# A decoder on one core: the four transfers per batch that sort attention sums by channel are issued by GpSimd and no longer by SyncE

## The chip, the core and the metric

The kernel is written for Trainium2 and runs on one core of one chip. A core has five engines that run their own instruction streams in order and meet at semaphores: TensorE (PE in the profile; PEld is its loading of weights), VectorE (DVE), ScalarE (ACT), GpSimd (POOL) and SyncE (SP), which only issues transfers (DMAs). ScalarE and GpSimd can issue transfers as well; all of them are carried out by the core's 16 DMA engines. The metric is the device time of one execution in microseconds (us), as the median of some runs.

## The reference

Two decoder layers on x (16 batches, 112 positions, 256 channels) and a context (16, 375, 256). The first layer has a state-space block, a cross-attention and a layer of routed experts, the second a minimal GRU, a delay attention and soft experts. The change is in the cross-attention, whose reference is, cut to what matters:

```
q = x @ Wq + bq; k, v = split(context @ Wkv + bkv)       # 16 heads of 16 channels
q, k = larope(q), larope(k)                               # rotation by position
scores = einsum('bhqd,bhkd->bhqk', q, k) * 64 ** -0.5
attn = softmax(where(mask, scores, -inf))
out = einsum('bhqk,bhkd->bhqd', attn, v)                  # then heads side by side, @ Wo + bo
```

## The kernel before, in words

**The stage.** The cross-attention is one stage of the program, between two barriers of all engines. Its loop runs over the 16 batches, and in each over 16 heads. Each engine has its own list, written out by hand, of what it does at which head; it follows the list in order, and a step that waits holds all that stands behind it on its engine.

**A head.** TensorE multiplies queries with keys (L1592), VectorE masks the scores and finds their extreme (L1703), ScalarE takes the exponential (L1786), TensorE turns the result over (L1602), and VectorE (L1709) or ScalarE (L1792) copies it out of PSUM. After each fourth head TensorE weighs the values (L1618). The value tiles have a column of ones beside each value, so that one product gives a weighed value and the total of the exponentials, in alternate partitions.

**The sums of a batch.** At head 1 of the next batch ScalarE copies the weighed values and totals of the batch out of PSUM into `o_sb` (`copy_sums`, L1797, semaphore `o_copied`). Four transfers then sort them by channel (`move_sums`): two for the weighed values, into `value_sum`, and two for the totals, into `power_sum`. Each reads 64 partitions (every second one) and in each partition two runs of 112 floats (448 bytes) and writes the same into 64 partitions. At head 12 VectorE takes the reciprocal of the totals (`invert`, L1714), for which it waits for all four (`o_moved`). At the end of its own list for the batch GpSimd multiplies the two (`scale_sums`, L1542, semaphore `o_scaled`); the product is the attention's output for that batch. Both `o_sb` and its sorted copies have two buffers.

**The keys.** In batch b TensorE projects the keys of batch b + 2 (heads 0 to 4, L1571), VectorE rotates them (L1691, heads 2 to 6), and GpSimd adds the products (`sum_keys`, L1517, L1518). The sum is split into three bfloat16 parts: ScalarE casts (L1781, heads 8, 12 and 14), and GpSimd subtracts what was cast (`lessen_keys`, L1523). SyncE stores the parts to DRAM (L1444) and loads them back stacked by head (`load_keys`, L1474, four transfers); the scores of batch b + 2 begin ten heads later, in batch b + 1.

**The queries.** They are made in four groups of four batches (the first in two parts). The first group is done ahead of the loop. In batches 0, 1 and 2 GpSimd turns the queries of one more group (`turn_queries`: four products at L1533, then L1536 and L1537), at the head of its list, ahead of `sum_keys`. ScalarE casts them into three parts at heads 7, 11 and 14 (`cast_queries`, L1817), for which it waits until they are turned, and GpSimd subtracts between the casts (L1527). SyncE stores the parts behind the key stacks (`store_queries`, L1454).

**SyncE's list.** For each batch: `move_sums` of the batch before (it waits for `o_copied`), `load_queries` (it waits for the scores of two batches before it, L1463), the three stores of key parts (each waits for its cast), the four loads of the key stacks, and in the first three batches `store_queries`. After the loop come the last three `move_sums`.

**GpSimd's list.** For each batch: `turn_queries` (batches 0 to 2 only), `sum_keys`, the subtractions, and `scale_sums` of the batch before. After the loop come the last three `scale_sums`. It issues no transfer in this stage; in the routed experts' stage it issues gathers and scatters of rows (L3122, L3128).

Of the kernel before, what the change touches and what calls it, by code (L numbers as in the profile page):

```python
# [24 lines left out]
B, L, D = 16, 112, 256  # L25
# [18 lines left out]
HALF = P // 2  # L44
# [55 lines left out]
def view(region, at, shape):  # L100
    v = region[0:shape[0], at:at + int(np.prod(shape[1:]))]
    if len(shape) == 3:
        return v.rearrange("p (a b) -> p a b", b=shape[2])
    if len(shape) == 4:
        return v.rearrange("p (a b c) -> p a b c", b=shape[2], c=shape[3])
    return v
# [170 lines left out]
class Steps:  # L277
# [9 lines left out]
    def wait(self):  # L287
        self.eng.wait_ge(self.sem, self.base + self.n)
# [19 lines left out]
def after_wait(eng, g):  # L308


    eng.sem_inc(g.waits_passed, 1)
# [966 lines left out]
def cross_attention(k, g, ins):  # L1278
# [12 lines left out]
    with ExitStack() as ctx:  # L1291
# [25 lines left out]
        o_copied, o_moved = k.sem("xattn_o_copied"), k.sems("xattn_o_moved", 2)  # L1317
        inverted, o_scaled = k.sem("xattn_inverted"), k.sem("xattn_o_scaled")
# [5 lines left out]
        with ExitStack() as c2:  # L1324
# [12 lines left out]
            o_sb = view(g.region_small, 0, [P, 2, QUADS, L])  # L1337
            value_sum, power_sum = view(g.region_small, 2 * QUADS * L, [P, 2, DH, L]), view(g.region_small, 2 * (QUADS + DH) * L, [P, 2, DH, L])
# [85 lines left out]
            def copies_of_group(n):  # L1424

                return [b for b in range(B) if b // BPC == GROUPS[n][0] and GROUPS[n][1].start <= b % BPC * L < GROUPS[n][1].stop]
# [9 lines left out]
            @block.sync  # L1436
            def _(sp):
                def store_parts(b, s):

                    wait(sp, ks_loaded[s], KL // 2 * (b - s))  # L1440
                    for n in range(PARTS):
                        sp.wait_ge(k_cast, PARTS * b + n + 1)
                        after_wait(sp, g)
                        sp.dma_start(k_dram[s, DH * n:DH * (n + 1)].rearrange("m p t -> p m t"), part[:, n]).then_inc(k_stored[n], 16)  # L1444

                def store_queries(n):
                    sem = q_first_stored if n == FIRST else q_stored[GROUPS[n][0] % 2]
                    if n == FIRST:
                        sp.wait_ge(q_first_cast, PARTS)
                    else:  # L1450
                        sp.wait_ge(q_cast, PARTS * n)
                    for b in copies_of_group(n):
                        cols = slice(b % BPC * L, (b % BPC + 1) * L)
                        sp.dma_start(q_dram[b].rearrange("n p l -> p n l"), q_part[:, GROUPS[n][0] % 2, :, :, cols].rearrange("p n m l -> p (n m) l")).then_inc(sem, 16)  # L1454

                def load_queries(b, s):

                    wait(sp, s_ready, NHEAD * (b - 1))
                    after_wait(sp, g)
                    at = 0  # L1460
                    for first, last in Q_PARTS:
                        rows = (last - first) * HD
                        sp.dma_start(qs[at:at + rows, s], q_dram[ds(b, 1), DH * first:DH * last].rearrange("b n (i h) l -> (b n i) h l", h=NHEAD)).then_inc(qs_loaded[s], 16)  # L1463
                        at += rows

                def load_keys(b, s):

                    wait(sp, s_ready, NHEAD * (b - 1))
                    after_wait(sp, g)
                    for first, last, at in sorted(K_ROWS, key=lambda rows: rows[1]):  # L1470
                        sp.wait_ge(k_stored[last - 1], 16 * (b + 1))
                        after_wait(sp, g)
                        rows = (last - first) * HD
                        sp.dma_start(ks[at:at + rows, s], k_dram[s, DH * first:DH * last].rearrange("n (i h) t -> (n i) h t", h=NHEAD)).then_inc(ks_loaded[s], 16)  # L1474

                def move_sums(b, s):

                    sp.wait_ge(o_copied, b + 1)
                    wait(sp, o_scaled, b - 1)
                    after_wait(sp, g)  # L1480
                    for e, to in enumerate((value_sum, power_sum)):
                        for n in range(2):
                            sp.dma_start(to[n * HALF:(n + 1) * HALF, s], o_sb[e::2, s, n::2]).then_inc(o_moved[s], 16)

                load_context(sp, 2)
                store_queries(FIRST)
                sp.wait_ge(q_first_stored, 16)
                load_queries(0, 0)
                store_parts(1, 1)
                load_keys(1, 1)  # L1490
                store_queries(OTHERS)
                sp.wait_ge(q_stored[0], 16 * (BPC - 1))
                load_queries(1, 1)
                for b in range(B - 2):
                    if b == 2:
                        sp.wait_ge(q_stored[1], 16 * BPC)
                    if b == 6:
                        sp.wait_ge(q_stored[0], 16 * (2 * BPC - 1))
                    if b == 10:
                        sp.wait_ge(q_stored[1], 16 * 2 * BPC)  # L1500
                    if b > 0:
                        move_sums(b - 1, (b - 1) % 2)
                    load_queries(b + 2, b % 2)
                    store_parts(b + 2, b % 2)
                    load_keys(b + 2, b % 2)
                    if b < NCH - 1:
                        store_queries(OTHERS + 1 + b)
                for b in range(B - 3, B):
                    move_sums(b, b % 2)

            @block.gpsimd
            def _(pool):
                def sum_keys(b):
                    pool.wait_ge(k_read, b + 1)

                    wait(pool, k_cast, PARTS * b)
                    pool.tensor_tensor(key[:, 0], turn[:, 0], turn[:, 2], ALU.subtract)  # L1517
                    pool.tensor_tensor(key[:, 1], turn[:, 1], turn[:, 3], ALU.add).then_inc(k_whole, 1)  # L1518

                def lessen_keys(b, n):  # L1520

                    pool.wait_ge(k_cast, PARTS * b + n + 1)
                    pool.tensor_tensor(key[:], key[:], part[:, n], ALU.subtract).then_inc(k_less, 1)  # L1523

                def lessen_queries(g_no, n):
                    pool.wait_ge(q_cast, PARTS * (g_no - 1) + n + 1)
                    pool.tensor_tensor(query_both(g_no), query_both(g_no), query_part(g_no, n), ALU.subtract).then_inc(q_less, 1)  # L1527

                def turn_queries(g_no):

                    pool.wait_ge(q_kept, g_no - OTHERS)
                    for n, table in enumerate((q_cos, q_sin, q_sin, q_cos)):
                        last = pool.tensor_tensor(by_length(turned_query(g_no, n)), by_length(query(g_no, n // 2)), over_batches(table, g_no), ALU.mult)  # L1533
                    last.then_inc(q_turned, 1)
                    pool.wait_ge(q_turned, g_no - OTHERS)
                    pool.tensor_tensor(query(g_no, 0), turned_query(g_no, 0), turned_query(g_no, 2), ALU.subtract)  # L1536
                    pool.tensor_tensor(query(g_no, 1), turned_query(g_no, 1), turned_query(g_no, 3), ALU.add).then_inc(q_whole, 1)  # L1537

                def scale_sums(b, s):

                    pool.wait_ge(inverted, b + 1)
                    pool.tensor_tensor(merged[:, :, chunk(b, L)], value_sum[:, s], power_sum[:, s], ALU.mult).then_inc(o_scaled, 1)  # L1542

                pool.memset(v[:], 1.0).then_inc(v_filled, 1)
                sum_keys(1)
                pool.wait_ge(q_whole, 2)
                for n in range(PARTS - 1):
                    lessen_keys(1, n)
                    lessen_queries(OTHERS, n)
                for b in range(B - 2):  # L1550
                    if b < NCH - 1:
                        turn_queries(OTHERS + 1 + b)
                    sum_keys(b + 2)
                    for n in range(PARTS - 1):
                        if b < NCH - 1:
                            lessen_queries(OTHERS + 1 + b, n)
                        lessen_keys(b + 2, n)
                    if b > 0:
                        scale_sums(b - 1, (b - 1) % 2)
                for b in range(B - 3, B):  # L1560
                    scale_sums(b, b % 2)

            @block.tensor
# [1966 lines left out]
```

## Time and profile before

| | |
|---|---|
| median of 3 runs | 2045.0 us (2042.35 to 2052.2) |
| the profiled execution's own time | 2048.68 us |
| its span, first to last instruction | 2046.9 us |
| mean granted clock of TensorE | 0.948 |
| busy: TensorE | 1773.0 us, 87% of the span |
| busy: VectorE | 1419.1 us, 69% |
| busy: ScalarE | 1044.8 us, 51% |
| busy: GpSimd | 1003.8 us, 49% |
| cross-attention's batch loop | about from 530 to 830 us |

The profile is of one execution. Busy time counts an engine's instructions, not its waits or the issuing of transfers. The granted clock is a share of full speed: 1.00 is 2.4 GHz, 0.50 is 1.2 GHz. In a timeline each row is an instruction (or some of one kind in a row) in order of start.

### The profile page before, as it was taken

Reading aid. Unit: us, or ns where it says so; the run is one execution under the profiler, and the core shown is the slowest. Engines: PE = TensorE matmul, PEld = TensorE weight load, DVE = VectorE, ACT = ScalarE, POOL = GpSimd, SP = SyncE. Lnnn points to the kernel's source line nnn. Section 1 sums busy time; section 2 is a strip of 40 time slices with the busy share of each in tenths; the row PEclk is TensorE's granted clock in tenths of the full one; section 3 lists DMA queues with packets and bytes.
Section 4 is the critical chain, followed back from the end, with each engine's and each line's share of the span. In section 5 each row is a group of like instructions: output and inputs, shape, how many; then the busy total and the mean of one; then the engine's idle time right before and its main releaser. Section 6 shows DMA issues by size and latency. Waiting matters only on the chain. (4 is left out here: it accounts for less than half of the span.)

```text
span 2046.9 us, 33436 instructions
## 1 busy us (share of the span) xinstructions
PE 1773.0 (87%) x11006; PEld 1109.1 (54%) x11006; DVE 1419.1 (69%) x2635; ACT 1044.8 (51%) x1948; POOL 1003.8 (49%) x756
## 2 busy tenths in 40 slices
PE   7967887889989999787889888888789989999799
PEld 4333444445667777444444444444654656665699
DVE  6779999993577887486555555554565348887893
ACT  4776667661788888336555555555222231114342
POOL 1269989891552321026566666666000009664342
PEclk9979999999999999898989898899899989999899
DMA  2034434334587775311546553632930044344640
GB/s 71 4 118 134 129 118 140 128 99 109 139 188 185 180 181 120 113 54 29 174 155 219 173 164 125 207 85 77 312 109 0 1 139 144 113 144 148 217 139 17
DMA packets 147377, 261.12 MB, mean 128 GB/s; under 512 B 39877, under 2 KB 104038, under 8 KB 144534
## 3 DMA queue, kind: packets, MB, share of 16 engines
q1 hardware_dynamic: 129846, 216.22, 35.6%
q0 software_dynamic: 13824, 37.77, 5.9%
q10 hardware_dynamic: 3536, 4.99, 0.9%
q8 instruction: 90, 1.47, 0.3%
q14 instruction: 81, 0.66, 0.1%
HBM read 205.82 MB, written 49.44 MB: 125 GB/s over the span
## 5 line engine op out<-in xcount | busy, mean ns | idle before, releaser
L3128 POOL DMA_INDIRECT moe_y<-ahead,moe_where x144 | 162.5, 1129 | 128.4 <-DVE ahead L3261 98.6
L3191 PE MATMUL moe_up_ps<-moe_w_tile,ahead 128*64 128x352 f32 x1152 | 211.0, 514 | 3.2 <-ACT moe_w_tile L3335 2.1
L2335 POOL TENSOR_TENSOR soft_power<-soft_logit,soft_high 128x1024 f32<-128x1024 f32 x28 | 66.2, 2363 | 293.2 <-DVE soft_high L2409 292.9
L3335 ACT ACTIVATE moe_w_tile<-moe_w 128x1216 f32 x144 | 175.3, 1219 | 24.0 <-issue 19.8
L3122 POOL DMA_INDIRECT ahead<-moe_tok,moe_where x144 | 143.1, 994 | 56.9 <-issue 43.3
L1786 ACT ACTIVATE xattn_prob<-xattn_sm,xattn_least 112x375 f32<-112x375 f32 x256 | 150.6, 603 | 28.7 <-DVE xattn_least L1703 27.5
L1023 POOL TENSOR_TENSOR mamba_x_state<-mamba_x_state,mamba_cx_all 128x896 f32<-128x896 f32 x64 | 133.7, 2090 | 26.7 <-DVE mamba_x_state L1081 26.7
L1017 POOL TENSOR_TENSOR xn<-mamba_u,mamba_b_all 128x896 f32<-128x896 f32 x64 | 133.6, 2091 | 14.5 <-DMA mamba_b_all<-mamba_b 14.5
L1703 DVE CUSTOM_DVE_ANT_0 xattn_sm<-xattn_s_ps,wide 112x375 f32<-112x375 f32 x256 | 130.1, 539 | 13.0 <-PE xattn_s_ps L1592 9.7
L3191 PEld LDWEIGHTS moe_up_ps<-moe_w_tile,ahead 128*64 128x64 f32 x1152 | 84.0, 150 | 100.6 <-issue 91.1
L1602 PE MATMUL xattn_pt_ps<-ident,xattn_prob 112*125 112x112 f32 x768 | 127.5, 275 | 6.0 <-ACT xattn_pt L1792 3.8
L1602 PEld LDWEIGHTS xattn_pt_ps<-ident,xattn_prob 112*125 112x125 f32 x768 | 114.7, 190 | 32.0 <-issue 14.0
L1081 DVE TENSOR_TENSOR_SCAN mamba_x_state<-xn,mamba_x_in 128x896 f32<-128x896 f32 x64 | 128.7, 2011 | 4.7 <-PE mamba_x_in L1116 4.7
L3255 DVE TENSOR_TENSOR moe_hid<-ahead,moe_up_ps 128x176 f32<-128x176 f32 x144 | 45.7, 333 | 113.6 <-ACT ahead L3341 78.8
L1121 PE MATMUL mamba_y<-mamba_x_state,ident 128*128 128x448 f32 x256 | 108.3, 545 | 16.7 <-POOL mamba_x_state L1023 16.7
L980 ACT ACTIVATE mamba_scaled<-wide,mamba_b_turned 128x256 f32<-128x256 f32 x224 | 95.8, 495 | 48.5 <-PE mamba_x_in L1116 47.5
L3112 DVE COPY moe_w_tile<-moe_w 128x1216 f32 x144 | 109.5, 802 | 11.4 <-issue 11.3
L1121 PE MATMUL mamba_y<-ahead_small,ident 128*128 128x448 f32 x256 | 107.7, 543 | 0.0
L2359 PE MATMUL soft_lg<-soft_phi,xn 128*128 128x512 f32 x224 | 102.7, 602 | 4.4 <-PEq L365 4.4
L1116 PE MATMUL mamba_x_in<-ident,mamba_scaled 128*128 128x128 f32 x448 | 63.0, 282 | 49.4 <-ACT mamba_scaled L980 35.6
L2444 ACT ACTIVATE soft_power<-soft_power 128x1024 f32<-128x1024 f32 x28 | 29.6, 1058 | 149.0 <-POOL soft_power L2335 149.0
L2370 PE MATMUL soft_mix<-soft_tok,soft_share 128*128 128x256 f32 x448 | 101.2, 380 | 2.4 <-POOL soft_share L2340 1.2
(458 smaller groups left out, 4276.8 us busy)
## 6 DMA issues: line engine op xcount, KB each, us to landing
moe_w<-moe_w SPq DMA_DIRECT2D x64, 480.0 KB
soft_w<-soft_w SPq DMA_DIRECT2D x16, 1024.0 KB, 6.5
mamba_b_all<-mamba_b SPq DMA_DIRECT2D x32, 448.0 KB
mamba_cx_all<-mamba_c SPq DMA_DIRECT2D x32, 448.0 KB, 3.9
mamba_cy_all<-mamba_c SPq DMA_DIRECT2D x32, 448.0 KB, 5.0
moe_w_tile<-moe_y SPq DMA_DIRECT2D x14, 1024.0 KB, 7.4
soft_logits<-soft_logit SPq DMA_DIRECT2D x28, 512.0 KB, 2.6
soft_logit<-soft_logits SPq DMA_DIRECT2D x14, 1024.0 KB, 5.3
```

What stands on the lines that cost most here:

```text
L1017: pool.tensor_tensor(y_in[:, j % 2], u[:, c0 + j % 2, tok], b_all[:, n % 2], ALU.mult).then_inc(y_fed, 1)
L1023: pool.tensor_tensor(x_state[:, j % 2], x_state[:, j % 2], cx_all[:, n % 2], ALU.mult).then_inc(x_read, 1)
L1081: dve.tensor_tensor_scan(x_state[:, j % 2], x_decay[:, j % 2], x_in[:, 0:HW], 0.0, ALU.mult, ALU.add).then_inc(x_scanned, 1)
L1121: mm = pe.matmul(y[:, j % 2, w, 0:CW], g.ident[:], src[:, j % 2, w * CW:(w + 1) * CW], start=False, stop=False, skip_group_check=True)
L1602: mm = pe.transpose(turned_probs(h)[:, c], prob[:, h % RING, c * KC:(c + 1) * KC], g.ident[0:L, 0:L])
L1703: dve.tensor_tensor_reduce(sm[:, h % RING], s_ps[0:L, (NHEAD * b + h) % S_RING, 0:S2], mask[:, s], -SCALE, BIG, ALU.add, ALU.min, least[:, ...
L1786: act.activation(prob[:, h % RING], sm[:, h % RING], ACT.Exp, bias=least[:, s, h:h + 1], scale=-1.0).then_inc(p_ready, 1)
L3112: copy(w_tile[:, s, i, n:n + 1].rearrange("p a m -> p (a m)"), w[:, ds(e & (RING - 1), 1)].rearrange("p a m -> p (a m)")).then_inc(w_place ...
L3122: pool.indirect_dma_start(xg[:, 2 * s + i], None, tok_dram, bass.IndirectOffsetOnAxis(ap=where[:, 0, t:t + 1], axis=0)).then_inc(gathered[ ...
L3128: pool.indirect_dma_start(y_dram, bass.IndirectOffsetOnAxis(ap=where[:, 1, t:t + 1], axis=0), y_sb[:, 2 * s + i], None).then_inc(y_stored[ ...
L3191: mm = pe.matmul(up_ps[n * HALF:(n + 1) * HALF, i, 0:2 * I], xT[:, s % 2, at:at + HALF], w_tile[:, s, i, n, h * 2 * I:(h + 1) * 2 * I], st ...
L3335: place_weights = weight_placer(act, 0, lambda to, src: act.activation(to, src, ACT.Copy))
```

## The change

`move_sums` is taken out of SyncE's list and put into GpSimd's. There it stands at the head of a batch's list, ahead of `turn_queries` and `sum_keys`; after the loop each of the last three stands ahead of its `scale_sums`. The transfers, their sizes and semaphores are the same, and so are the two waits, for `o_copied` and for `o_scaled`, now GpSimd's own. (`after_wait`, an increment of a semaphore that nothing waits for, is left out.) VectorE's wait for `o_moved` and ScalarE's are as before.

```diff
                 # SyncE
-                def move_sums(b, s):
-                    sp.wait_ge(o_copied, b + 1)
-                    wait(sp, o_scaled, b - 1)
-                    after_wait(sp, g)
-                    for e, to in enumerate((value_sum, power_sum)):
-                        for n in range(2):
-                            sp.dma_start(to[n * HALF:(n + 1) * HALF, s], o_sb[e::2, s, n::2]).then_inc(o_moved[s], 16)
...
-                    if b > 0:
-                        move_sums(b - 1, (b - 1) % 2)
                     load_queries(b + 2, b % 2)
...
-                for b in range(B - 3, B):
-                    move_sums(b, b % 2)
                 # GpSimd
+                def move_sums(b, s):
+                    pool.wait_ge(o_copied, b + 1)
+                    wait(pool, o_scaled, b - 1)
+                    for e, to in enumerate((value_sum, power_sum)):
+                        for n in range(2):
+                            pool.dma_start(to[n * HALF:(n + 1) * HALF, s], o_sb[e::2, s, n::2]).then_inc(o_moved[s], 16)
...
                 for b in range(B - 2):
+                    if b > 0:
+                        move_sums(b - 1, (b - 1) % 2)
                     if b < NCH - 1:
                         turn_queries(OTHERS + 1 + b)
                     sum_keys(b + 2)
...
                 for b in range(B - 3, B):
+                    move_sums(b, b % 2)
                     scale_sums(b, b % 2)
```

## Rows read from the trace of the kernel before

**Rows 1.** Busy time (and instructions) of each engine from 530 to 830 us.
```profile
core 0: us, PE busy (x) PEld busy (x) DVE busy (x) ACT busy (x) POOL busy (x), PEclk, DMA share, GB/s
530.00:830.00 300.00, 271.31 (x2853) 209.31 (x2853) 232.84 (x711) 248.15 (x516) 107.48 (x96) 0.98 0.71 165
```
**Rows 2.** Waits, 530 to 830 us: who for whom, us, times, longest.
```profile
PE xattn_s_ps L1592 <- DMA xattn_ks<-xattn_k_parts: 6.8, 8, 1.6
...
DVE ahead_small L1714 <- DMA ahead_small<-ahead_small: 9.9, 4, 5.7
```
**Rows 3.** VectorE's timeline (start, us, instruction, [idle before]): reciprocals.
```profile
569.57 1.55 DVE L1714 RECIPROCAL ahead_small<-ahead_small 128x224 f32<-128x224 f32 x1 [1.20 <-DMA ahead_small<-ahead_small]
...
589.40 1.55 DVE L1714 RECIPROCAL ahead_small<-ahead_small 128x224 f32<-128x224 f32 x1 [0.86 <-DMA ahead_small<-ahead_small]
...
609.78 1.55 DVE L1714 RECIPROCAL ahead_small<-ahead_small 128x224 f32<-128x224 f32 x1 [2.16 <-DMA ahead_small<-ahead_small]
...
826.88 1.55 DVE L1714 RECIPROCAL ahead_small<-ahead_small 128x224 f32<-128x224 f32 x1 [5.70 <-DMA ahead_small<-ahead_small]
```
**Rows 4.** TensorE's timeline: the first key projection of batches 1, 2 and 3.
```profile
555.10 0.81 PE L1571 MATMUL xattn_kv_ps<-ahead 128*128 128x375 f32 x2
...
575.27 0.81 PE L1571 MATMUL xattn_kv_ps<-ahead 128*128 128x375 f32 x2
...
595.10 0.81 PE L1571 MATMUL xattn_kv_ps<-xattn_context,ahead 128*128 128x375 f32 x2
```
**Rows 5.** GpSimd's gathers in the experts' stage: all (ns), then two in the timeline.
```profile
L3122 POOL DMA_INDIRECT ahead<-moe_tok,moe_where x144: 942/988/1574, 956.2 to 1411.0; - x144
...
957.74 0.95 POOL L3122 DMA_INDIRECT ahead<-moe_tok,moe_where  x1 [0.31 <-issue]
959.00 0.95 POOL L3122 DMA_INDIRECT ahead<-moe_tok,moe_where  x1 [0.30 <-issue]
```
**Rows 6.** SyncE's timeline: sums in batch 3, key stacks and sums later, last sums.
```profile
604.38 3.68 SPq L1483 DMA_DIRECT2D ahead_small<-ahead_small  x4
...
668.81 5.51 SPq L1474 DMA_DIRECT2D xattn_ks<-xattn_k_parts  x4
674.43 2.58 SPq L1483 DMA_DIRECT2D ahead_small<-ahead_small  x4
...
822.95 2.54 SPq L1483 DMA_DIRECT2D ahead_small<-ahead_small  x4
```
**Rows 7.** GpSimd's timeline: `turn_queries` of batch 1 and a later key sum.
```profile
552.36 4.43 POOL L1533 TENSOR_TENSOR wide<-wide,ahead 128x448 f32<-128x448 f32 x4
...
557.96 1.15 POOL L1537 TENSOR_TENSOR wide<-wide 128x448 f32<-128x448 f32 x1
...
676.52 0.85 POOL L1517 TENSOR_TENSOR xattn_key<-xattn_turn 128x375 f32<-128x375 f32 x1 [9.25 <-DVE xattn_turn L1691]
```
**Rows 8.** ScalarE's timeline: copies of the sums (L1797), first query casts (L1817).
```profile
555.93 0.57 ACT L1797 ACTIVATE ahead_small<-xattn_o_ps 128x448 f32<-128x448 f32 x1
...
562.32 0.94 ACT L1817 ACTIVATE xattn_q_part<-wide 128x896 bf16<-128x896 f32 x1
...
576.12 0.54 ACT L1797 ACTIVATE ahead_small<-xattn_o_ps 128x448 f32<-128x448 f32 x1
...
582.49 0.94 ACT L1817 ACTIVATE xattn_q_part<-wide 128x896 bf16<-128x896 f32 x1
...
670.17 0.54 ACT L1797 ACTIVATE ahead_small<-xattn_o_ps 128x448 f32<-128x448 f32 x1
...
822.31 0.54 ACT L1797 ACTIVATE ahead_small<-xattn_o_ps 128x448 f32<-128x448 f32 x1 [0.98 <-PE xattn_o_ps L1618]
```
**Rows 9.** Stretches of batch 3, columns as in rows 1.
```profile
612.00:614.00 2.00, 1.86 (x12) 1.53 (x15) 1.91 (x7) 2.00 (x5) 0.07 (x1) 0.62 0.39 72
614.00:616.00 2.00, 2.00 (x28) 1.67 (x29) 0.62 (x4) 2.00 (x6) 0.00 (x0) 0.52 0.89 252
```
**Rows 10.** The stretch in which the last four transfers run, columns as in rows 1.
```profile
824.00:827.00 3.00, 0.00 (x0) 0.00 (x0) 0.12 (x1) 0.00 (x0) 0.00 (x0) 0.52 0.28 77
```
**Rows 11.** TensorE's timeline: the transpose released by the gather issued at 957.74.
```profile
960.52 0.69 PE L3169 MATMUL moe_x_ps<-ident,ahead 128*128 128x128 f32 x2 [0.60 <-DMA ahead<-moe_tok,moe_where]
```

## The prediction

> **What bounds the kernel now.** I read the busy time of the cross-attention's batch loop first: a stretch of 300 us in which TensorE is busy for 271.3, ScalarE for 248.2, VectorE for 232.8 and GpSimd for 107.5 [rows 1]. TensorE has little room, ScalarE some, and GpSimd looks two thirds idle; that average hides the first batches. Next the waits in the same stretch [rows 2]: TensorE stood 6.8 us in eight waits for key stacks, and VectorE 9.9 us in four waits for the moved sums. Where those four are is told by VectorE's timeline [rows 3]: 1.20, 0.86 and 2.16 us ahead of the reciprocals of batches 1, 2 and 3 (4.22 together), and 5.70 at the end of the stage. The first three are what the change can take away: in these batches SyncE also stores query parts ahead of `move_sums`, so the four transfers go out late. In the later batches the reciprocal doesn't wait.
>
> Such a wait passes on in full. The first key projection of batches 1, 2 and 3 begins at 555.10, 575.27 and 595.10 [rows 4]: batch 1 takes 20.17 us, batch 2 19.83, a difference of 0.34, which is just that between their waits (1.20 and 0.86). So a stall of an engine that works in order in this loop is priced at its length.
>
> **The four issues on GpSimd.** The trace has no plain transfer issued by GpSimd. The nearest rows are its indirect gathers of 128 rows: 0.95 us each and 0.30 idle behind, one every 1.26 us, with 942 to 1574 ns over all 144 [rows 5]. A transfer of `move_sums` also has 128 pieces (64 partitions, two runs of 448 bytes). SyncE pays 2.54 us for the same four [rows 6]. So four issues cost GpSimd from 2.5 us (SyncE's price) to 7.5 (the longest gather with its gap, 4 x 1.87); I take the value of the gathers, 4 x 1.26 = 5.0, as there too it is GpSimd that writes the pieces.
>
> **Batches 1 and 2: the term that decides.** In the new order GpSimd first waits for ScalarE's copy of the sums, then issues, and only then runs `turn_queries`, whose result ScalarE needs at head 7 (`cast_queries`). Before, GpSimd turned the queries of batch 1 from 552.36 to 559.11 (six instructions, 6.75 us) [rows 7], well ahead of the cast at 562.32 [rows 8]. Now the copy ends at 556.50 [rows 8]; 0.1 later (as SyncE's issue follows the copy at the end of the stage [rows 6, 8]) the issues begin, take 5.0, and the turning ends at 556.6 + 5.0 + 6.75 = 568.35. ScalarE stands at its cast for 6.0 us, and with it its exponentials, behind which TensorE's transposes and VectorE's score reads are queued. In batch 2 the copy ends at 576.66, the turning at 588.5, and the cast was at 582.49 [rows 8]: again 6.0. Bounds by the issue price: 3.6 each at 2.5 us, 8.5 each at 7.5. Batch 3 has no queries to turn, so its issues have only the keys behind them.
>
> Against this stand the three waits of VectorE that go. In batch 3 SyncE issued the four transfers from 604.38 to 608.06 [rows 6], and the reciprocal waited until 609.78; on GpSimd only the copy, early in the batch at head 1, is ahead of them, and the reciprocal comes at head 12. That is -4.22 [rows 3].
>
> **TensorE's clock.** In batch 3, behind the 2.16 us wait, the granted clock was 0.62 and 0.52 for 4 us, in which TensorE was busy for 3.86 [rows 9], so at or near its lower level of 1.2 GHz: 4 us gave 2 x 0.62 + 2 x 0.52 = 2.28 us of work at full clock, a loss of 1.7. That drop goes with its wait. Two stalls of 6 us come in its place, so I count two drops and one less: +1.7 (from -1.7, if the clock holds in both, to +3.4).
>
> **Batches 4 to 13: mostly hidden.** GpSimd was idle there until VectorE had turned the next keys. The copy of the sums ends at 670.71 [rows 8] and the key sum starts at 676.52 [rows 7]: 5.8 us of cover for 5.1 of issues. If that cover is gone, each us over 5.8 delays the first key cast of ScalarE, once per batch (eleven of them from batch 3 on). At 5.0 the cost is nothing; at 7.5 it is 11 x 1.8 = 20 us.
>
> **The queue.** On SyncE the four transfers are issued behind the key stacks (the stacks are issued from 668.81, the sums from 674.43 [rows 6]), and what SyncE does next, `load_queries`, waits for TensorE's scores anyway, so freeing SyncE of 2.6 us per batch moves no store or load of keys that is late. What sets a key stack's arrival is the last cast, its store, and then the load: `move_sums` is no link of it. The change of time in this chain therefore lies between -6.8 us (all eight waits go [rows 2]) and +0.84 for each of eleven batches, since the four transfers kept all 16 DMA engines busy for 3.00 x 0.28 = 0.84 us when alone [rows 10], and now run beside the stacks and no longer behind them. Only the last of the four is issued after the last stack; I take 0.1 us for each of the waiting batches, +1.
>
> On this the Trainium skill has a rule, in "DMA: Bandwidth & Descriptors", section "Issuing engines are not separate DMA queues": transfers started from several engines end up interleaved on the same 16 DMA engines, and a second issuer saves only the issuing time. By it nothing of the 6.8 us comes back; by the most hopeful reading of the rows all of it would, and the sum would be 8 us lower.
>
> **The end of the stage.** The last copy ends at 822.85, SyncE issues from 822.95 and VectorE is released at 826.88 [rows 3, 6, 8]. From GpSimd the last of the four starts 3 x 1.26 later, at 826.72. A gather that started at 957.74 released TensorE at 960.52, 2.78 later [rows 5, 11]. So the reciprocal starts at 829.5: +2.6 (0 at SyncE's price, +5.1 at the longest gather's), with nothing beside it.
>
> **Sum.** 6.0 + 6.0 - 4.2 + 1.7 + 1.0 + 2.6 = +13.1 us on the profiled execution's 2048.68 (span 2046.9). The median of the runs shown is 2045.0, 3.7 below it; I put the sum on the median: 2058.
>
> **The rivals.** *The issue is as cheap on GpSimd as on SyncE.* For it: the same count of pieces and no indices to read. Against it: the gathers' steady 0.95. At 2.5 us: 3.6 + 3.6 - 4.2 + 1.7 = +4.7 without the end: 2050, no change that can be told.
>
> *VectorE holds GpSimd off while it issues.* Each issue is as long as the longest gather: 8.5 + 8.5 - 4.2 + 1.7 + 1 + 5.1 + 20 = +41, 2086. It decides if the issues often come out over 1.45 us, the price at which the cover of 5.8 is used up. Against it: half of the 144 gathers took 988 ns or less while VectorE worked beside them [rows 5]. In the Trainium skill, "SBUF — State Buffer", section "SBUF: two separate sides", stands the rule behind it: a transfer issued by GpSimd is starved of its descriptors while VectorE runs a copy in a two-port mode.
>
> *The issue runs beside GpSimd's arithmetic* (the faster side): the place is `turn_queries`, which then starts 1.2 us (four gaps of 0.30) behind the copy. Each stall is 2.2 us, too short to be sure of a clock drop: 4.4 - 4.2 - 1.7, and 1.3 less at the end: -2.8, 2042; if the key waits go too, 2035. It decides if the turning starts less than about 2.5 us behind the copy. For it speaks only that a gather's data move after its instruction has ended; against it, that the gathers never overlap one another [rows 5].
>
> **How the numbers follow.** Forecast 0.60, cheap issue 0.20, VectorE's hold 0.10, side by side 0.10. The forecast's own spread is 2051 to 2066 (one clock drop more or less, key chain -6.8 to +4). The range reaches down to the cheap issue and into the side-by-side case, and part of the way to the hold: 2044 to 2074. About 0.5%, 10 us, can be told from no change here. Slower than 2055: most of the forecast and all of the hold, 0.60. Faster than 2035: 0.06, half of the side-by-side case. The rest, 0.34, between.
>
> **What would show it.** In the changed kernel's timeline: GpSimd's four issues right behind the copy in each batch, near 5 us in sum; `turn_queries` of batches 1 and 2 behind them; ScalarE idle for some 6 us ahead of two query casts, with TensorE's clock down behind each; no wait of VectorE ahead of the reciprocals of batches 1 to 3; the key sum of later batches still released by VectorE; the last reciprocal 6.7 us behind the last copy. TensorE's waits for key stacks stay near 7 us. The prediction is wrong if the query casts don't wait, or if the key waits vanish or double.

## The result, and the profile after

The changed kernel took 2072.2 us (median of 10 runs, 2066.65 to 2079.72) against 2046.82 of the kernel before beside it (10 runs): a ratio of 1.0126, 95% interval 1.0106 to 1.0146, that is 25.4 us slower. The forecast was 2058, slower, in a range of 2044 to 2074. Direction and range hold the result, but the loss forecast was 13 us, half of what came. The missing half sits in two places: the key stacks, a term that the forecast put at 1.0 us, and a wait at the end of the stage that was in none of its terms. The range reached so far up for VectorE's hold on GpSimd, which did not come; that it still holds the result is luck. A run of the same program on another chip gave 1.0124 (1.0078 to 1.017).

The profiled execution of the changed kernel took 2069.98 us of its own time (span 2068.2, mean granted clock 0.946), 21.3 more than that of before. First the batch loop, columns as in [rows 1]:

```profile
530.00:850.00 320.00, 276.48 (x2852) 214.17 (x2852) 235.06 (x711) 249.31 (x516) 147.63 (x160) 0.95 0.66 155
```

TensorE's work is the same, the stretch is 20 us longer. GpSimd has 40 us more, its 64 issues. The waits in that stretch, as in [rows 2]:

```profile
PE xattn_s_ps L1590 <- DMA xattn_ks<-xattn_k_parts: 14.0, 10, 2.6
...
ACT xattn_q_part L1815 <- POOL wide L1524: 7.5, 2, 3.9
DVE ahead_small L1712 <- DMA ahead_small<-ahead_small: 5.7, 1, 5.7
```

The reader is to see three things: TensorE's wait for key stacks went from 6.8 to 14.0 us; ScalarE has a new wait, on `turn_queries`, in two batches; VectorE's wait for moved sums is down to the one at the end, so the three of batches 1 to 3 are gone as meant. Now the timeline: copies of the sums by ScalarE (L1795), GpSimd's issues (L1532), the query cast (L1815), SyncE's issue of the key stacks (L1474), the end.

```profile
556.30 0.57 ACT L1795 ACTIVATE ahead_small<-xattn_o_ps 128x448 f32<-128x448 f32 x1
557.18 2.73 POOL L1532 DMA_DIRECT2D ahead_small<-ahead_small  x4 [4.40 <-ACT ahead_small L1795]
...
566.68 0.95 ACT L1815 ACTIVATE xattn_q_part<-wide 128x896 bf16<-128x896 f32 x1 [3.89 <-POOL wide L1524]
568.12 0.94 PE L1600 MATMUL xattn_pt_ps<-ident,xattn_prob 112*125 112x112 f32 x3 [4.28 <-ACT xattn_pt L1790]
...
624.99 0.54 ACT L1795 ACTIVATE ahead_small<-xattn_o_ps 128x448 f32<-128x448 f32 x1
...
665.00 3.90 SPq L1474 DMA_DIRECT2D xattn_ks<-xattn_k_parts  x4
...
667.20 2.47 POOL L1532 DMA_DIRECT2D ahead_small<-ahead_small  x4 [3.73 <-ACT ahead_small L1795]
672.88 0.84 POOL L1504 TENSOR_TENSOR xattn_key<-xattn_turn 128x375 f32<-128x375 f32 x1 [3.21 <-DVE xattn_turn L1689]
...
840.09 0.54 ACT L1795 ACTIVATE ahead_small<-xattn_o_ps 128x448 f32<-128x448 f32 x1 [0.98 <-PE xattn_o_ps L1616]
840.92 2.47 POOL L1532 DMA_DIRECT2D ahead_small<-ahead_small  x4 [1.58 <-ACT ahead_small L1795]
844.70 1.55 DVE L1712 RECIPROCAL ahead_small<-ahead_small 128x224 f32<-128x224 f32 x1 [5.73 <-DMA ahead_small<-ahead_small]
846.34 0.65 POOL L1537 TENSOR_TENSOR wide<-ahead_small 128x224 f32<-128x224 f32 x1 [2.95 <-DVE ahead_small L1712]
852.54 0.39 SPq L228 DMA_DIRECT2D ahead_small<-moe_gate_w  x1
```

Four issues take 2.47 us (2.73 in the first row), not 5.0. The query cast still waits 3.89 us, and TensorE stands for 4.28. The last line is the first work of the next stage: it starts 5.55 us behind the end of GpSimd's last product (846.99), and the profile shows no instruction of any engine between. Before, the same two rows were these, 0.30 apart; the first line is the copy at which batches 1 to 3 end:

```profile
615.49 0.55 ACT L1797 ACTIVATE ahead_small<-xattn_o_ps 128x448 f32<-128x448 f32 x1
...
828.51 0.66 POOL L1542 TENSOR_TENSOR wide<-ahead_small 128x224 f32<-128x224 f32 x1 [6.96 <-DVE ahead_small L1714]
829.47 0.40 SPq L228 DMA_DIRECT2D ahead_small<-moe_gate_w  x1
```

And the clock around the stall of batch 1, then behind that of batch 2, stretches of 2 us, columns as in [rows 1]:

```profile
564.00:566.00 2.00, 0.00 (x0) 0.00 (x0) 0.01 (x2) 0.00 (x0) 1.92 (x3) 0.79 1.23 227
566.00:568.00 2.00, 0.00 (x0) 0.00 (x0) 0.00 (x0) 1.32 (x3) 2.00 (x3) 0.50 1.13 170
568.00:570.00 2.00, 1.88 (x6) 1.61 (x7) 0.83 (x2) 2.00 (x5) 2.00 (x2) 0.50 0.05 8
570.00:572.00 2.00, 2.00 (x8) 1.69 (x8) 0.69 (x4) 1.57 (x5) 1.67 (x2) 0.50 0.30 86
572.00:574.00 2.00, 2.00 (x35) 1.60 (x33) 1.50 (x2) 2.00 (x5) 1.19 (x1) 1.00 0.92 240
...
594.00:596.00 2.00, 2.00 (x9) 1.70 (x8) 1.01 (x4) 2.00 (x5) 2.00 (x2) 0.50 0.03 4
596.00:598.00 2.00, 2.00 (x9) 1.69 (x8) 0.52 (x2) 1.57 (x4) 1.22 (x1) 0.50 0.55 156
598.00:600.00 2.00, 2.00 (x23) 1.58 (x26) 1.70 (x2) 1.23 (x4) 1.65 (x1) 0.67 0.69 174
```

In batch 1 TensorE stood, the granted clock fell to 0.50 (1.2 GHz), and TensorE worked 3.88 us at that level, in which 1.9 us of work at full clock were lost. In batch 2 it worked 6.00 us at 0.50 to 0.67, some 2.7 lost.

The copies of the sums cut the stage into pieces that both kernels have, and [rows 8] hold the first and last of before:

| stretch, profiled executions | before, us | after, us | change | forecast |
|---|---|---|---|---|
| up to the first copy (555.93, 556.30) | | | +0.4 | 0 |
| batches 1 to 3, first to fourth copy | 59.56 | 68.69 | +9.1 | +9.5 |
| batches 4 on, fourth to last copy | 206.82 | 215.10 | +8.3 | +1.0 |
| last copy to the next stage's first work | 7.16 | 12.45 | +5.3 | +2.6 |
| rest of the program | | | -1.8 | 0 |
| together | | | +21.3 | +13.1 |

### The profile page after: what moved, and what is told of

The parts are those of the page before. It is cut to its first block and busy times, and to the rows that moved or that the text cites. A ratio compares the mean times of both kernels' runs of the same rounds, so it can differ in the third digit from the quotient of the medians.

```text
span 2068.2 us, 33432 instructions
## 1 busy us (share of the span) xinstructions
PE 1777.2 (86%) x11006; PEld 1112.7 (54%) x11006; DVE 1421.8 (69%) x2635; ACT 1047.3 (51%) x1948; POOL 1043.7 (50%) x820
## 5 line engine op out<-in xcount | busy, mean ns | idle before, releaser
L1600 PE MATMUL xattn_pt_ps<-ident,xattn_prob 112*125 112x112 f32 x768 | 129.4, 278 | 13.3 <-ACT xattn_pt L1790 11.5
L1701 DVE CUSTOM_DVE_ANT_0 xattn_sm<-xattn_s_ps,wide 112x375 f32<-112x375 f32 x256 | 130.3, 539 | 13.6 <-PE xattn_s_ps L1590 9.7
L1590 PE MATMUL xattn_s_ps<-xattn_ks,xattn_qs 128*112 128x375 bf16 x256 | 88.1, 345 | 20.6 <-DMA xattn_ks<-xattn_k_parts 14.0
```

The source lines that it names most:

```text
L1600: mm = pe.transpose(turned_probs(h)[:, c], prob[:, h % RING, c * KC:(c + 1) * KC], g.ident[0:L, 0:L])
L1701: dve.tensor_tensor_reduce(sm[:, h % RING], s_ps[0:L, (NHEAD * b + h) % S_RING, 0:S2], mask[:, s], -SCALE, BIG, ALU.add, ALU.min, least[:, ...
```

## The experiments

Each has the ratio to the kernel before on the same chip, with its 95% interval, since the chips differ (medians of before from 2046.8 to 2060.9 us). The other columns are from one profiled execution each: batches 1 to 3 and batches 4 on as in the table above, TensorE's waits for key stacks, and the gap between GpSimd's last product and the next stage.

| kernel | ratio | batches 1-3 | 4 on | key waits | gap |
|---|---|---|---|---|---|
| before | 1 | 59.6 | 206.8 | 6.8 | 0.30 |
| changed | 1.0126 (1.0106 to 1.0146) | 68.7 | 215.1 | 14.0 | 5.55 |
| after_again | 1.0124 (1.0078 to 1.017) | 72.3 | 215.3 | 15.4 | 5.55 |
| e1_behind_turn | 1.0084 (1.0055 to 1.0113) | 56.0 | 222.7 | 21.5 | 5.55 |
| e1_again | 1.0051 (1.0028 to 1.0074) | 55.1 | 222.4 | 17.5 | 5.55 |
| e2_last_on_sync | 1.0166 (1.0131 to 1.0202) | 68.7 | 221.8 | 18.7 | 4.89 |
| e3_one_load_on_gpsimd | 1.0001 (0.9981 to 1.0021) | 62.2 | 212.7 | 10.5 | 0.40 |
| e4_sync_ahead | 0.9984 (0.9964 to 1.0004) | 55.8 | 206.0 | 8.2 | 0.30 |
| e4_again | 0.9974 (0.9956 to 0.9992) | 55.1 | 206.3 | 8.0 | 0.29 |
| e5_first_half | 1.0020 (0.9996 to 1.0044) | 55.1 | 211.0 | 11.2 | 2.94 |
| e6_one_row | 0.9989 (0.9971 to 1.0008) | 55.1 | 201.5 | 2.5 | 5.54 |
| e7_after_key_stacks | 1.0118 (1.0092 to 1.0144) | 61.9 | 230.8 | 11.5 | 0.31 |
| e8_scalar_issues | 1.0252 (1.0215 to 1.0288) | 68.2 | 259.3 | 0 | 0.30 |
| e9_behind_key_sum | 1.0036 (1.0016 to 1.0055) | 59.4 | 211.2 | 8.7 | 5.55 |

**The stall of batches 1 and 2.** The transfers go one place later in GpSimd's list:

```diff
                 for b in range(B - 2):
-                    if b > 0:
-                        move_sums(b - 1, (b - 1) % 2)
                     if b < NCH - 1:
                         turn_queries(OTHERS + 1 + b)
+                    if b > 0:
+                        move_sums(b - 1, (b - 1) % 2)
                     sum_keys(b + 2)
```

> The changed kernel with the four transfers one place later in GpSimd's list: behind turn_queries, still ahead of sum_keys. Theory: the wait for ScalarE's copy at the head of the list held turn_queries back, ScalarE's first query cast waited for it (3.9 and 3.6 us in batches 1 and 2), TensorE stood for 4.3 and 4.0 us and then ran two or three slices of 2 us at half clock. Then batches 1 and 2 fall from 25.8 and 25.5 us back to 19 to 20 us each, the casts wait for GpSimd under 0.5 us, and the time falls by 11 to 13 us to about 2060 us. The waits for key stacks (14.0 us) and the idle 5.5 us at the end of the stage stay, since neither hangs on this order. Rival: the long batches come from the transfers themselves or from later key sums; then batches 1 and 2 stay above 23 us and the time above 2068 us.

The three batches took 18.9, 18.9 and 18.2 us, no query cast waited for GpSimd, and some 8 us of the 25 came back (ratio 1.0126 to 1.0084, each on its own chip). Run again:

> GpSimd's transfers behind turn_queries once more, on one chip with the next kernel: batches 1 to 3 of 18.9, 18.9 and 17.3 to 18.2 us, waits for key stacks of 14 to 21 us, a gap of 5.55 us at the end.

```profile
556.57 0.55 ACT L1795 ACTIVATE ahead_small<-xattn_o_ps 128x448 f32<-128x448 f32 x1
...
611.64 0.54 ACT L1795 ACTIVATE ahead_small<-xattn_o_ps 128x448 f32<-128x448 f32 x1
```

Three batches in 55.07 us (18.90, 18.88, 17.29; before the change 20.19, 19.83, 19.54). By the two ratios (1.0084 and 1.0051) 8 to 15 us came back, around the 11 to 13 expected. In two of the stretches of batch 1 shown above, TensorE now works through at full clock:

```profile
566.00:568.00 2.00, 2.00 (x24) 1.46 (x26) 1.45 (x4) 2.00 (x5) 2.00 (x2) 1.00 1.19 216
568.00:570.00 2.00, 2.00 (x33) 1.60 (x22) 1.79 (x4) 2.00 (x5) 1.51 (x2) 1.00 0.82 236
```

So the stall and its clock cost 68.69 - 55.07 = 13.6 us, and the three waits that the change does away with were worth 59.56 - 55.07 = 4.5 us (1.29, 0.95 and 2.25 by batch). The waits for key stacks and the gap stay, as expected; the waits are even longer. From batch 4 on the order of the work is the changed kernel's, so the 215 to 223 us of the changed kernel, after_again, e1 (both runs) and e2 show the spread of one order; all of them lie above the 206 to 213 us of before, e3 and e4, in which SyncE issues. The nearest pair is 2.4 us apart (215.1 and 212.7); on one chip after_again and e4_again are 9.0 apart.

**The gap at the end.** In e2 SyncE issues the transfers of batches 14 and 15, on semaphores of their own (GpSimd's list first, then the end of SyncE's):

```diff
                 for b in range(B - 3, B):
-                    move_sums(b, b % 2)
+                    if b == B - 3:
+                        move_sums(b, b % 2)
                     scale_sums(b, b % 2)
...
+                for b in range(B - 2, B):
+                    move_sums(b, b % 2)
```

> The changed kernel, but the transfers of the last two batches (14 and 15) are issued by SyncE; those of batches 0 to 13 stay with GpSimd. Theory: the 5.5 us between GpSimd's last product and the first work of the next stage is the stage's end waiting for GpSimd's own transfer queue, whose last transfers were issued 6 us before. Then with GpSimd's last transfer some 27 us older the gap falls to 0.3 us, as before the change, and the time by 5 us to about 2067 us. Rival: any transfer of GpSimd in the stage makes its end wait, however old: the gap stays at 5 to 6 us and the time at 2072 us. Second rival: the gap belongs to the product that reads what the transfers wrote; then it shrinks with the issue moved, but the wait of VectorE's last reciprocal grows by as much, and the time stays.

In e3 the kernel before lets GpSimd issue one load of a context (TensorE's wait for it is left out here):

```diff
-                load_context(sp, 2)
...
+                pool.dma_start(context_of(2), ins["ctxT"][ds(2, 1)].rearrange("b (h p) t -> p (b h) t", p=P)).then_inc(third_loaded, 16)
                 pool.memset(v[:], 1.0).then_inc(v_filled, 1)
```

> The kernel before, with one single transfer of GpSimd added to the stage: the load of batch 2's context at the stage's start, some 300 us ahead of its end, is issued by GpSimd in place of SyncE. All sums move in SyncE's list as before. If any transfer of GpSimd in a stage makes the stage's end wait, the gap between GpSimd's last product and the next stage's first work goes from 0.3 to 5 or 6 us, and the time from 2047 to 2052 us. If only transfers that are recent do, the gap stays at 0.3 us and the time at 2047 us.

The timeline of e2, then that of e3:

```profile
854.37 0.66 POOL L1548 TENSOR_TENSOR wide<-ahead_small 128x224 f32<-128x224 f32 x1 [6.94 <-DVE ahead_small L1727]
...
859.92 0.40 SPq L228 DMA_DIRECT2D ahead_small<-moe_gate_w  x1
```

```profile
838.23 0.66 POOL L1541 TENSOR_TENSOR wide<-ahead_small 128x224 f32<-128x224 f32 x1 [6.96 <-DVE ahead_small L1717]
...
839.29 0.40 SPq L228 DMA_DIRECT2D ahead_small<-moe_gate_w  x1
```

Neither theory of e2 fits: the gap is neither 0.3 nor 5.55 but 4.89, though GpSimd's last transfer is now 31 us old at the product (issued until 823.11). Nor is it any transfer at all: with one it is 0.40. 0 transfers give 0.30, 1 gives 0.40, 56 give 4.89 and 64 give 5.55, a line of 82 ns for each. That e2 as a whole came out slower than the changed kernel is not explained by this; its waits for key stacks were 18.7 us and its interval overlaps that of the changed kernel. Two runs more test the line, and the key stacks with it.

**What holds up the key stacks.** In e5 GpSimd issues the transfers of batches 0 to 7, behind `turn_queries`, and SyncE the others (GpSimd's list first, then SyncE's; the latter's transfers have semaphores of their own):

```diff
+                    if 0 < b <= 8:
+                        move_sums(b - 1, (b - 1) % 2)
...
+                    if b > 8:
+                        move_sums(b - 1, (b - 1) % 2)
```

> GpSimd issues the transfers of batches 0 to 7 only (32 of them, behind turn_queries); SyncE issues those of batches 8 to 15 as before the change. On the gap at the end of the stage: the runs so far fit 0.3 us plus 82 ns for each transfer that GpSimd issued in the stage (64 give 5.55, 56 give 4.89, 1 gives 0.40), so 32 give 2.9 us. Rival: it goes by the age of the last one; that is now over 100 us, and the gap is near 0.4 us. On the key stacks: if GpSimd's transfers, which set out 3 to 6 us sooner than SyncE's, run beside the key stacks' loads and hold them up, batches 9 to 14 take what they took before the change (17.3 to 18.7 us, 0.3 to 1.0 us of waits each) and only batches 3 to 8 take longer (18 to 21 us). Rival: the waits come from a delay that the early batches carry along, or from the chip's state; then both halves look alike. Time by the first theories: 5 us of gap go to 2.6, half of some 8 us of key waits goes, so some 7 us below the kernel with all 64 behind turn_queries, 2055 to 2060 us.

Key stacks and end in e5's timeline:

```profile
626.42 0.37 PE L1602 MATMUL xattn_s_ps<-xattn_ks,xattn_qs 128*112 128x375 bf16 x1 [3.07 <-DMA xattn_ks<-xattn_k_parts]
...
701.88 0.37 PE L1602 MATMUL xattn_s_ps<-xattn_ks,xattn_qs 128*112 128x375 bf16 x1 [1.63 <-DMA xattn_ks<-xattn_k_parts]
...
753.89 0.37 PE L1602 MATMUL xattn_s_ps<-xattn_ks,xattn_qs 128*112 128x375 bf16 x1 [0.29 <-DMA xattn_ks<-xattn_k_parts]
...
831.31 0.66 POOL L1550 TENSOR_TENSOR wide<-ahead_small 128x224 f32<-128x224 f32 x1 [6.95 <-DVE ahead_small L1727]
...
834.91 0.40 SPq L228 DMA_DIRECT2D ahead_small<-moe_gate_w  x1
```

The gap is 2.94: the line's 2.9, though the last of GpSimd's transfers is 137 us old. The waits for key stacks are 8.6 us in five waits up to 701.88, while GpSimd issues, and 2.6 us in four waits behind it, where SyncE does. One execution holds both halves, so no difference of chips stands between them. Nor do later batches wait less by themselves: in the two runs of e1, where GpSimd issues throughout, the waits up to 705 us and behind it are 12.5 and 9.0 us, and 9.1 and 8.4.

In e6 GpSimd issues all of them behind `turn_queries`, but nearly no bytes: from batch 2 on each transfer leaves out 63 of its 64 partitions, so this kernel does not compute the attention.

```diff
+                            rows = HALF if b < 2 else 1
-                            pool.dma_start(to[n * HALF:(n + 1) * HALF, s], o_sb[e::2, s, n::2]).then_inc(o_moved[s], 16)
+                            pool.dma_start(to[n * HALF:n * HALF + rows, s], o_sb[e:e + 2 * rows - 1:2, s, n::2]).then_inc(o_moved[s], 16)
```

> All 64 transfers issued by GpSimd behind turn_queries, but from batch 2 on each moves one partition's row pair of 896 bytes instead of 64 of them (the other rows keep what batches 0 and 1 left, so the sums are not the reference's). If the bytes in flight beside the key stacks' loads hold these up, the waits for key stacks fall from 14 to 21 us to 7 to 10 us, as with SyncE's moves or less. If it is GpSimd's queue as such, or the order of the engines' work, they stay at 14 us or more. The gap at the end of the stage: 5.5 us if it counts transfers (64), under 1.2 us if it counts what the transfers are split into (8 full ones and 56 of one row).

Of e6 the waits (530 to 860 us), then the timeline of its end:

```profile
PE xattn_s_ps L1591 <- DMA xattn_ks<-xattn_k_parts: 2.5, 5, 0.8
```

```profile
820.11 0.66 POOL L1538 TENSOR_TENSOR wide<-ahead_small 128x224 f32<-128x224 f32 x1 [2.72 <-DVE ahead_small L1713]
...
826.31 0.39 SPq L228 DMA_DIRECT2D ahead_small<-moe_gate_w  x1
```

Without the bytes the waits are 2.5 us, less than half of SyncE's, and batches 4 on take 201.5. The issues themselves still cost 2.05 us for four. So the bytes beside the key stacks' loads make TensorE wait, not GpSimd's issuing. The loads themselves say the same: the median time from issue to landing of those of 375 KB is 6.1 us before, 6.5 in the changed kernel and 6.0 in e6. And the gap is 5.54 with 64 transfers of hardly any size: it counts transfers, not what they are split into.

> The changed kernel itself once more, so that the next two have it on their own chip: 1.0 to 1.5% over the kernel before, waits for key stacks of 14 us or more, a gap of 5.55 us at the end of the stage. If its waits for key stacks come out at 7 to 10 us here, their doubling in the first profile was chance.

The changed kernel on the same chip as e5 and e6: the doubled waits are no chance (15.4 us).

**Early start, or GpSimd's queue?** In the changed kernel the transfers set out from 667.20 to 669.67, while SyncE issues the four key stacks from 665.00 to 668.90; before, SyncE's came behind the stacks [rows 6]. Two runs move the start. e9 leaves the transfers with GpSimd and lets them set out later:

```diff
                     sum_keys(b + 2)
+                    if b > 0:
+                        move_sums(b - 1, (b - 1) % 2)
...
-                        if h == 12 and precedes(b):
+                        if h == 15 and precedes(b):
                             invert(b - 1, 1 - s)
```

> GpSimd's transfers one place later still, behind the two instructions that sum the next keys, so that they set out some 8 us behind ScalarE's copy instead of 1, when the next batch's key stacks have nearly landed; VectorE's reciprocal goes from head 12 to head 15 so that it does not wait for them. If it is the bytes beside the key stacks' loads that cost, the waits for key stacks fall from 14 to 21 us to 10 or less, and the time falls by some 8 us against the kernel with the transfers behind turn_queries. Rival: the transfers now meet the store of the key parts and the loads of queries, and GpSimd's next subtraction stands 2.5 us behind them, so that the second key part is cast and stored late: the waits for key stacks stay at 14 us or more and the time within 3 us or above.

The waits of e9 (530 to 850 us):

```profile
PE xattn_s_ps L1590 <- DMA xattn_ks<-xattn_k_parts: 8.7, 7, 1.9
...
ACT xattn_q_part L1815 <- POOL wide L1514: 3.0, 2, 1.6
```

From 17.5 to 8.7 us, about what SyncE's transfers leave, and 211.2 us for batches 4 on. Of the rival one part came too: in batches 1 and 2 the query cast now waits 3.0 us for GpSimd's subtraction behind the issues, which takes 4.3 us back in batches 1 to 3. The net gain on one chip was 3 us (ratios 1.0051 and 1.0036, whose intervals overlap), not 8. So the start is enough to explain the waits; GpSimd's queue need not be blamed.

e8 sends the transfers as early from ScalarE, in `copy_sums`, and none from SyncE or GpSimd:

```diff
                     act.activation(o_sb[:, s], o_ps[:, 0:QUADS * L].rearrange("p (r l) -> p r l", l=L), ACT.Copy).then_inc(o_copied, 1)
+                    act.wait_ge(o_copied, b + 1)
+                    wait(act, o_scaled, b - 1)
+                    for e, to in enumerate((value_sum, power_sum)):
+                        for n in range(2):
+                            act.dma_start(to[n * HALF:(n + 1) * HALF, s], o_sb[e::2, s, n::2]).then_inc(o_moved[s], 16)
```

> The kernel before with the four transfers issued by ScalarE, right behind its own copy of the sums, and none by SyncE or GpSimd. They set out as early as GpSimd's did and beside the key stacks' loads, but in ScalarE's queue. If the early start beside the key stacks is what counts, the waits for key stacks are 12 us or more here too; if it is GpSimd's queue that counts, they stay at 7 to 10 us. No transfer of GpSimd is in the stage, so the gap at its end is 0.3 us, and the query casts wait for nothing. The price: ScalarE stands for its own copy (about 0.5 us) and for four issues (1.3 to 2.5 us) in every batch; if it has no room for 3 us, a batch grows by that much, 2055 to 2090 us; if it has, 2045 to 2052 us.

```profile
715.24 4.24 ACTq L1789 DMA_DIRECT2D ahead_small<-ahead_small  x4
719.58 0.61 ACT L1773 ACTIVATE xattn_prob<-xattn_sm,xattn_least 112x375 f32<-112x375 f32 x1 [4.37 <-issue]
```

ScalarE's timeline shows the price: 4.24 us for the four, in which its exponentials stand. A single issue is no dearer there (632 ns in the median of 64), but the second of these four stands for 2.13 us. Every batch grew to 20 to 23 us, and with that much slack TensorE never waited for a key stack. On early start against queue these waits say nothing, and the loads don't settle it: those of 375 KB took 6.5 us to land, as in the changed kernel, the one of 562.5 KB 5.6 us (5.9 in the changed kernel, 5.7 before).

**Two other orders on SyncE.** e4 changes the kernel before only in batches 1 to 3; e7 does the same and, in every batch, waits for the key stacks too. First the edit of e4:

```diff
-                    if b > 0:
+                    if b >= NCH:
                         move_sums(b - 1, (b - 1) % 2)
...
                     if b < NCH - 1:
+                        move_sums(b, b % 2)
                         store_queries(OTHERS + 1 + b)
```

> The kernel before, with nothing given to GpSimd: in batches 1 to 3 SyncE's list has the four transfers ahead of the store of the next query group, not behind it. Theory: the three waits of VectorE's reciprocal (1.20, 0.86 and 2.16 us) came from that store alone, so they go, with the 1 us of low clock that batch 3 paid behind them: 4 to 5 us less, about 2042 us. Rival: the transfers now run beside the last key stacks, which land later by what the transfers take; the waits for key stacks in batches 1 to 4 grow by 1 us a batch, and the time stays within 2 us of 2047.

> SyncE's transfers ahead of the store of the next query group in batches 1 to 3, as once before, now beside the two other orders: 2 to 4 us under the kernel before.

The three waits of VectorE are gone, batches 1 to 3 take 55.1 to 55.8 us as with GpSimd's best order, and the key waits grow by about 1 us in all. 0.16 and 0.26% faster; the second interval excludes no change, the first doesn't. It is the one order with correct sums that beat the kernel before, by 3 to 5 us. The edit that e7 adds:

```diff
                     sp.wait_ge(o_copied, b + 1)
+                    if b + 2 < B:
+                        sp.wait_ge(ks_loaded[s], KL * (b // 2 + 2))
```

> The kernel before with SyncE's transfers ahead of the store of the next query group in batches 1 to 3, and with one wait more ahead of them: until the next batch's key stacks have landed. If the bytes of the transfers beside the key stacks' loads make TensorE wait (2.5 us in the stage with hardly any bytes, 7 to 10 with SyncE's, 14 to 21 with GpSimd's), the waits fall towards 2.5 us. The transfers then set out some 5 us later, and land close to VectorE's reciprocal at head 12, so that may wait 0 to 1 us a batch; the query load and the key parts' store behind them in SyncE's list start about 1 us later. Theory: the gain outweighs that, 2038 to 2043 us. Rival: SyncE's list is what delays now: the key parts are stored late, the next key stacks land late, waits for key stacks of 10 us or more and 2047 to 2055 us.

The waits of e7 (530 to 850 us):

```profile
DVE ahead_small L1717 <- DMA ahead_small<-ahead_small: 18.6, 12, 3.0
...
PE xattn_s_ps L1595 <- DMA xattn_ks<-xattn_k_parts: 11.5, 7, 2.9
```

The rival was right, and its price too low: VectorE waits for the later sums, some 1.5 us in each of 12 batches, and the waits for key stacks are 11.5 us. That SyncE's next stores, which go out behind the transfers, make the key stacks late is the rival's reading; no run sets it apart.

## Why the prediction missed, step by step

- **What the change takes away**: the waits held, the clock did not. Waits of 4.2 us and 1.7 us for the clock of batch 3 were put down, 5.9 together; the runs show 4.5. Batch 3 shrank by 2.25 us for a wait of 2.16, so hardly any of the 1.7 was there to gain: [rows 9] show ScalarE busy for all 4.00 us of the low clock, so TensorE's slower work need not have held anything up.
- **Price of an issue: wrong.** Taken from the indirect gathers [rows 5] as 5.0 us for four, it is 2.47 (614 ns each in the median, 852 at the most), SyncE's price [rows 6] and the lower bound. The cheap-issue rival had this step right: its stalls of 3.6 us each came out as 3.89 and 3.6.
- **Place of the stall** right, **size** wrong twice. ScalarE waited 7.5 us where 12 were forecast, and TensorE lost 1.9 and 2.7 us of work to the clock where two drops of 1.7 were. If all of that delayed the loop, which no run shows by itself, it makes 7.5 + 4.6 = 12.1 of the 13.6 us shown by e1_again; the rest stays open. For stalls and two drops 15.4 had been forecast. That batches 1 to 3 came out at +9.1 for a forecast +9.5 is luck: the cost was 1.8 too high and the gain 1.4 too high.
- **Cover in batches 4 to 13** right: the key sum still waits 3.06 to 3.21 us for VectorE in all ten.
- **The queue: wrong, and the largest miss**, +1.0 forecast, +8.3 come. The prediction had named doubled key waits as a sign that it is wrong, and 6.8 became 14.0. The step reckoned with the 0.84 us that four transfers keep the DMA engines busy [rows 10], but charged it to the last of the four only, as the others are issued ahead of the last stack. It is their bytes in flight beside the stacks that count: hardly any give 2.5 us of waits, SyncE's behind the stacks 7 to 10, GpSimd's amid them 14 to 21. The bound of 11 x 0.84 = 9 us, written down and not taken, was near in this pair of profiles, but it is no bound: the runs of e1 took 222 to 223 us from batch 4 on, 16 more than before. The Trainium skill's rule in "DMA: Bandwidth & Descriptors", section "Issuing engines are not separate DMA queues", was weighed for "nothing of the 6.8 us comes back"; it says that such transfers interleave, and the trace agrees as far as it goes: with the sums issued amid the key loads these land later (those of 375 KB 6.5 us after issue for 6.1) and the waits doubled.
- **The end of the stage: wrong in both halves.** The +2.6 for slow issues is 0.04 (4.61 us from the last copy to the reciprocal, 4.57 before). The gap behind the last product, 5.25 us longer than before, was in no term and no rival; it counts GpSimd's transfers.
- **VectorE's hold on GpSimd** didn't come: 64 issues at 614 ns in the median, 852 at the most, with VectorE busy beside them. Whether any of VectorE's work there was of the kind that the rival needs, no run shows.

What stays open: whether an early start from a queue of another engine costs the key stacks as much; and what GpSimd does in the gap, since the profile shows no instruction of it there. Nor is it known whether the gap can be hidden. In every run here GpSimd's product was the last work of the stage. In the kernel before, the experts' stage has 288 gathers and scatters of GpSimd, the last of them from 1432.83 to 1433.80, and it ends so:

```profile
1500.74 1.09 DVE L518 TENSOR_TENSOR xn<-x,moe_h_ps 128x896 f32<-128x896 f32 x1 [0.87 <-PE moe_h_ps L512]
1503.35 0.37 SPq L265 DMA_DIRECT2D delay_w_q<-delay_w_q  x1
```

The gap is 1.52 us, where 288 times 82 ns would be 23.6. Either gathers and scatters do not count, or GpSimd had done what it does there in the 68 us in which others still worked.

## What to carry to other kernels

Ask of a moved transfer what it will now fly beside, not only who issues it: 224 KB per batch that had queued behind the key stacks cost 7 us of waits and more once they were issued amid them. A wait at the head of an in-order list is paid by everything behind it, here with TensorE's clock on top; look one place further down the list before changing the engine. When an early transfer is all that is wanted, reorder the queue that has it: that gave 55.1 and 55.8 us for three batches, for about 1 us more of key waits.

## What the runs showed of the hardware that was not expected

- At the end of this stage all engines stood 82 ns longer for each transfer that GpSimd had issued in it, whatever the age of the last one (some 3 to 330 us) or the size (896 bytes to 56 KB): gaps of 0.30, 0.40, 2.94, 4.89 and 5.55 us for 0, 1, 32, 56 and 64; the 2.94 had been forecast from the others as 2.9. The experts' stage shows that this cannot be carried over to every stage.
- A plain transfer of 128 pieces costs about the same issued by GpSimd, SyncE or ScalarE: 614, 607 and 632 ns in the median of 64. Of ScalarE's four, one stood for some 2 us in the row shown (4.24 for the four). With one partition each, four still cost GpSimd 2.05 for 2.47, so most of it goes by the transfer and not by its pieces.
